# A new order within the iteration of a two-layer modulated-convolution kernel on one Trainium2 core

## What was changed

TensorE's order in an iteration was composition v, part of the dense product, first convolution, dense, composition u, dense, composed convolution, dense, transposes, dense. It becomes v, first convolution, a few matmuls of the dense product, u, most of the dense product, composed convolution, the rest of the dense product (and in the second layer the ranks), transposes. Only the last iteration of the second layer keeps the transposes inside the dense product.

- The sums of both batches of the first convolution go to one bank (`comp_ps[1]`), ahead of its other products, and both are told of together (`p_acc` by 2). The other products wait for `turned_low` of the pair before, which reads the same banks.
- The transposes of a batch are taken out of PSUM by one copy of 512 columns on ScalarE and one subtraction on VectorE, where it was 384 and 128 each. The dense product waits for both.
- ScalarE: `f_high` ahead of `y_high`, `t_high` between the two; `gate_exp` behind both `x_take`; `w2_high` and `prep` ahead of `sum_scaled`.
- VectorE: `f_low` and `t_low` ahead of `prep_behind_v`; `w2_low` ahead of `conv_out`; `ffn_result` ahead of `turned_low`.

The openings of both layers are adapted in the same sense (not shown). Lines "..." mark what is left out.

```diff
@@ -105,7 +105,7 @@
         u_ps = comp_ps[1][:, 0:7 * C].rearrange("p (s c) -> p s c", c=C)
-        m_ps = [b[:, 0:QL] for b in comp_ps]
+        m_ps = [comp_ps[1][:, h * QL:(h + 1) * QL] for h in range(2)]
...
@@ -697,7 +697,7 @@
-        act.wait_ge(s["p_acc"], halves(j, h))
+        act.wait_ge(s["p_acc"], halves(j, 1))
         nc.scalar.activation(sig[:, h, 0:HL:2], m_ps[h], ACT.Copy,
...
@@ -712,12 +712,12 @@
-    def t_high(j):
+    def t_high(j, h):
+        act.wait_ge(s["g_made"], 2 * j + h + 1)
+        nc.scalar.copy(tw[h][:, 0, :, 0, :], t_f[h][:, :, :]).then_inc(s["t_hi"], 1)
+    def t_sides(j):
         for h in range(2):
-            act.wait_ge(s["g_made"], 2 * j + h + 1)
-            nc.scalar.copy(tw[h][:, 0, :, 0, :], t_f[h][:, :, :]).then_inc(s["t_hi"], 1)
-        for h in range(2):
             act.wait_ge(s["t_lo"], 2 * j + h + 1)
...
@@ -730,10 +730,12 @@
         mix_scaled(j, 1)
+        f_high(j)
         y_high(j, 0)
-        f_high(j)
+        t_high(j, 0)
         y_high(j, 1)
-        t_high(j)
+        t_high(j, 1)
+        t_sides(j)
...
@@ -742,17 +744,22 @@
-    def turned_high(j, first=False):
-        for part, ks in enumerate((slice(0, 6), slice(6, 8))):
-            if part and not first:
-                act.wait_ge(s["ffn_acc"], len(BLOCKS[ly["lora"]]) * j)
-            for h in range(2):
-                if part:
-                    act.wait_ge(s["ct_ready"], 4 * j + h + 1)
-                else:
-                    act.wait_ge(s["ct_acc"], 2 * j + h + 1)
-                nc.scalar.copy(ct_h[:, ks, h, :],
-                               conv_ps[h][:, :].rearrange("p (k o) -> p k o", o=C)[:, ks, :]).then_inc(s["ct_hi"], 1)
+    def turned_high(j, last=False):
+        if last and ly["lora"]:
+            for part, ks in enumerate((slice(0, 6), slice(6, 8))):
+                for h in range(2):
+                    if part:
+                        act.wait_ge(s["ffn_acc"], len(BLOCKS[True]) * j)
+                        act.wait_ge(s["ct_ready"], 4 * j + h + 1)
+                    else:
+                        act.wait_ge(s["ct_acc"], 2 * j + h + 1)
+                    nc.scalar.copy(ct_h[:, ks, h, :], conv_ps[h][:, :].rearrange("p (k o) -> p k o", o=C)[:, ks, :]
+                                   ).then_inc(s["ct_hi"], 1)
+            return
+        for h in range(2):
+            act.wait_ge(s["ct_acc"], 2 * j + h + 1)
+            nc.scalar.copy(ct_h[:, :, h, :],
+                           conv_ps[h][:, :].rearrange("p (k o) -> p k o", o=C)).then_inc(s["ct_hi"], 2)
...
@@ -835,24 +848,24 @@
             y_high(j, 1)
+        x_take(j, 0, last)
+        x_take(j, 1, last)
         if ly["lora"]:
             gate_exp(j - 1)
-        x_take(j, 0, last)
-        x_take(j, 1, last)
         if last and not ly["lora"]:
             act.wait_ge(layers[1]["s"]["base_ready"], 2)
             w2_high(layers[1], 0)
+        elif not composed and not last:
+            w2_high(ly, j + 1)
+        if step is not None:
+            prep(step)
         sum_scaled(j, 0)
-        if not composed and not last:
-            w2_high(ly, j + 1)
         x_next(j, 0, last)
         sum_scaled(j, 1)
-        if step is not None:
-            prep(step)
         x_next(j, 1, last)
         if ly["lora"]:
             zt_out(j - 1)
-        turned_high(j)
+        turned_high(j, last)
...
@@ -1333,10 +1346,10 @@
         mix_out(j, 1)
+        f_low(j)
+        t_low(j)
         if step is not None:
             prep_behind_v(step)
-        f_low(j)
-        t_low(j)
...
@@ -1348,12 +1361,21 @@
-    def turned_low(j, part):
-        ks = (slice(0, 6), slice(6, 8))[part]
+    def turned_low(j, last=False):
+        if last and ly["lora"]:
+            for part, ks in enumerate((slice(0, 6), slice(6, 8))):
+                for h in range(2):
+                    dve.wait_ge(s["ct_hi"], 4 * j + 2 * part + h + 1)
+                    v.tensor_tensor(ct_l[:, ks, h, :], conv_ps[h][:, :].rearrange("p (k o) -> p k o", o=C)[:, ks, :],
+                                    ct_h[:, ks, h, :].bitcast(F32), ALU.subtract).then_inc(s["ct_ready"], 1)
+                if not part:
+                    for e in range(len(BLOCKS[True])):
+                        ffn_result(ly, j - 1, e)
+            return
         for h in range(2):
-            dve.wait_ge(s["ct_hi"], 4 * j + 2 * part + h + 1)
-            v.tensor_tensor(ct_l[:, ks, h, :], conv_ps[h][:, :].rearrange("p (k o) -> p k o", o=C)[:, ks, :],
-                            ct_h[:, ks, h, :].bitcast(F32), ALU.subtract).then_inc(s["ct_ready"], 1)
+            dve.wait_ge(s["ct_hi"], 4 * j + 2 * h + 2)
+            v.tensor_tensor(ct_l[:, :, h, :], conv_ps[h][:, :].rearrange("p (k o) -> p k o", o=C),
+                            ct_h[:, :, h, :].bitcast(F32), ALU.subtract).then_inc(s["ct_ready"], 2)
...
@@ -1466,16 +1487,16 @@
             prep_behind_t(step)
-        conv_out(j, 0)
         if last and not ly["lora"]:
...
             w2_low(ly, j + 1)
+        conv_out(j, 0)
         conv_out(j, 1)
-        turned_low(j, 0)
-        for e in range(len(BLOCKS[ly["lora"]])):
-            ffn_result(ly, j - 1, e)
-        turned_low(j, 1)
+        if not (last and ly["lora"]):
+            for e in range(len(BLOCKS[ly["lora"]])):
+                ffn_result(ly, j - 1, e)
+        turned_low(j, last)
...
@@ -1637,15 +1658,15 @@
-    s, begin, late = ly["s"], 2 if opens else 0, 0 if opens else CHUNKS - 2
+    s, begin = ly["s"], 2 if opens else 0
     for i in range(lo, hi):
...
             if not e:
-                pe.wait_ge(s["ct_ready"], 4 * j + 2)
+                pe.wait_ge(s["ct_ready"], 4 * j + (2 if opens else 4))
             pe.wait_ge(s["ffn_out"], block_outs(ly, j, e))
-        if k == late and not e and not part:
+        if opens and not k and not e and not part:
             pe.wait_ge(s["ct_ready"], 4 * j + 4)
...
@@ -1774,26 +1795,32 @@
-    def stage_mix(j, h, first=False):
-        pe.wait_ge(s["x_ready"], halves(j, h))
-        if not first:
-            pe.wait_ge(s["ct_ready"], 4 * j)
-        elif ly["lora"]:
-            pe.wait_ge(layers[0]["s"]["ct_ready"], 4 * NPAIR)
+    def stage_mix(j, first=False):
         w = [(w1_h[:, i * P:(i + 1) * P], w1_l[:, i * P:(i + 1) * P]) for i in range(3)]
...
         def sums():
-            if not h:
-                pe.wait_ge(s["v_ready"], 2 * j + 2)
-            three(m_ps[h], *w[2], o_h[h][:, mid], o_l[h][:, mid], True, True).then_inc(s["p_acc"], 1)
+            for h in range(2):
+                pe.wait_ge(s["x_ready"], halves(j, h))
+                last = three(m_ps[h], *w[2], o_h[h][:, mid], o_l[h][:, mid], not h, True)
+            last.then_inc(s["p_acc"], 2)
+        def crosses(h):
+            pe.wait_ge(s["x_ready"], halves(j, h))
+            if not first:
+                pe.wait_ge(s["ct_ready"], 4 * j if type(j) is int else 4 * j + 2 * h - 2)
+            elif ly["lora"]:
+                pe.wait_ge(layers[0]["s"]["ct_ready"], 4 * NPAIR)
+            three(conv_ps[h][:, 0:QL], *w[0], d_h[h][:, 0, mid], d_l[h][:, 0, mid], True, True)
+            three(conv_ps[h][:, QL:2 * QL], *w[1], d_h[h][:, 1, mid], d_l[h][:, 1, mid], False, True
+                  ).then_inc(s["conv_acc"], 1)
...
             sums()
-        three(conv_ps[h][:, 0:QL], *w[0], d_h[h][:, 0, mid], d_l[h][:, 0, mid], True, True)
-        three(conv_ps[h][:, QL:2 * QL], *w[1], d_h[h][:, 1, mid], d_l[h][:, 1, mid], False, True).then_inc(s["conv_acc"], 1)
+        crosses(0)
+        crosses(1)
         if late:
...
@@ -1912,54 +1936,52 @@
         stage_v(j)
-        ffn(ly, j - 1, 0, 9)
-        stage_mix(j, 0)
-        stage_mix(j, 1)
-        ffn(ly, j - 1, 9, 12)
+        stage_mix(j)
+        ffn(ly, j - 1, 0, 3)
         stage_u(j)
-        ffn(ly, j - 1, 12, 33)
+        ffn(ly, j - 1, 3, 36)
         stage_conv(j, 0)
         stage_conv(j, 1)
-        ffn(ly, j - 1, 33, 39)
+        ffn(ly, j - 1, 36, 48)
         stage_turn(j)
-        ffn(ly, j - 1, 39, 48)
         if step is not None:
...
         ffn(ly, 0, 18, 21, True)
-        stage_mix(1, 0)
-        stage_mix(1, 1)
+        stage_mix(1)
         ffn(ly, 0, 21, 24, True)
         stage_u(1)
         pe.wait_ge(s["fw_ready"], 2 * CHUNKS)
-        ffn(ly, 0, 24, 44, True)
+        ffn(ly, 0, 24, 40, True)
         stage_conv(1, 0)
         stage_conv(1, 1)
-        ffn(ly, 0, 44, 46, True)
+        ffn(ly, 0, 40, 48, True)
         stage_turn(1)
-        ffn(ly, 0, 46, 48, True)
-    def body_lora(j, composed=False):
+    def body_lora(j, composed=False, last=False):
         if not composed:
...
             pe.wait_ge(s["f_dve"], 2 * j + 2)
-        ffn(ly, j - 1, 0, 13)
-        stage_mix(j, 0)
-        stage_mix(j, 1)
-        ffn(ly, j - 1, 13, 17)
+        stage_mix(j)
+        ffn(ly, j - 1, 0, 4)
         if not composed:
             stage_u(j)
-        ffn(ly, j - 1, 17, 49)
+        ffn(ly, j - 1, 4, 54)
         stage_conv(j, 0)
```

(37 more changed lines are left out.)

## The computation

```python
# layer 0 and layer 1, each: _cond (four modulated convolutions), then _ffn. x: (64, 64, 1024)
def _layer(x, style, w, b, mw, mb, typ):              # K = 3, C = 64
    s = style @ mw.T + mb
    weight = SCALE * w * s[:, None, :, None]
    demod = lax.rsqrt(jnp.sum(weight * weight, axis=(2, 3)) + EPS)
    weight = weight * demod[:, :, None, None]
    if typ == 'same':
        out = jax.vmap(_conv_same)(x, weight) + b[None, :, None]
    elif typ == 'upsample':
        out = jax.vmap(_conv_up)(x, weight.transpose(0, 2, 1, 3)) + b[None, :, None]
        out = _blur(out, 2.0 * blur_k, (1, 1))
    elif typ == 'downsample':
        out = jax.vmap(_conv_down)(_blur(x, blur_k, (2, 2)), weight) + b[None, :, None]
```

```python
# _L0_ffn: jnp.einsum('bsd,ed->bse', x, identity)
# _L1_ffn:
y = jnp.einsum('bth,oh->bto', x, W_base) + b_base
z = jnp.einsum('bth,erh->bter', x, lora_A[active])
contribs = jnp.einsum('bter,eor->bteo', z, lora_B[active]) * SCALING
logits = (jnp.einsum('bth,eh->bte', x, router_W) + router_b)[..., active]
alpha = jax.nn.softmax(jnp.log(domain_prior[active] + EPS) + logits / GAMMA, axis=-1)
return y + jnp.einsum('bteo,bte->bto', contribs, alpha)
# both: x = x + ffn(cond(x))
```

## Baseline

| | value |
|---|---|
| median of three runs | 1544.16 us |
| profiled execution, its own time | 1543.98 us |
| its span, from first to last instruction | 1542.2 us |
| mean granted TensorE clock (share of 2.4 GHz) | 0.993 |
| TensorE matmuls (PE) | 1448.2 us busy, 94% |
| VectorE (DVE) | 1107.2 us busy, 72% |
| ScalarE (ACT) | 877.4 us busy, 57% |
| GpSimd (POOL) | 839.6 us busy, 54% |
| DMA | 94 GB/s mean; the load of x lands 7.8 us after its issue (median), at most 8.8 |

### Its profile

One profiled execution on the slowest core, in us unless ns is written; L12 is line 12 of the kernel. 1 busy time (PEld: TensorE's weight loads), 2 busy tenths in 40 slices (PEclk: granted clock), 3 DMA queues, 4 the chain that ended last, 5 costly groups with the idle time before them and its releaser, 6 DMA issues.

```text
span 1542.2 us, 29163 instructions
## 1 busy us (share of the span) xinstructions
PE 1448.2 (94%) x9235; PEld 1326.7 (86%) x9235; DVE 1107.2 (72%) x2291; ACT 877.4 (57%) x2070; POOL 839.6 (54%) x928
## 2 busy tenths in 40 slices
PE   6799999999999999999989999999999999999999
PEld 4688888888888888888779898998988989989888
DVE  7677667766676666666776877777778778777785
ACT  5465566566655666565555655555556556555552
POOL 4265556565655565655525655555556546555561
PEclk9899999999999999999999999999999999999999
DMA  6144423442343333433432332332433323323321
GB/s 148 42 113 110 110 84 83 114 111 78 88 110 97 82 95 109 109 108 89 139 101 83 81 109 60 103 105 59 109 87 76 109 70 93 108 56 109 96 67 69
DMA packets 56637, 145.16 MB, mean 94 GB/s; under 512 B 19365, under 2 KB 21861, under 8 KB 56586
## 3 DMA queue, kind: packets, MB, share of 16 engines
q1 hardware_dynamic: 55928, 144.19, 34.6%
q10 hardware_dynamic: 658, 0.30, 0.1%
HBM read 110.92 MB, written 33.55 MB: 94 GB/s over the span
## 4 chain that ended last, share of the span: by engine, by line
PE 41%; DVE 28%; issue 18%; POOL 10%; ACT 1%; DVEq 1%; DMA 0%; SPq 0%; POOLq 0%; ACTq 0%
PE bank L1651 17%; PE bank L1503 6%; PE bank L1505 6%; PE bank L1504 6%; DVE tw L1325 6%; DVE t_f L1322 5%; POOL d_l L408 4%; POOL d_f L404 3%; DVE tw L1329 3%; POOL o_l L409 2%; PE bank L1822 2%; DVE t_f L1317 2%; DVE w_l L1111 2%; DVE conv_buf L1348 2%; PE bank L1683 1%
## 5 line engine op out<-in xcount | busy, mean ns | idle before, releaser
L404 POOL TENSOR_TENSOR d_f<-sig 128x512 f32<-128x512 f32 x256 | 267.7, 1057 | 619.6 <-DVE sig L1311 412.6
L1651 PE MATMUL bank<-fw_h,ct_h 128*128 128x354 f32 (+2 forms) x1256 | 447.9, 357 | 2.1 <-DVE ct_l L1355 1.4
L1651 PE MATMUL bank<-fw_l,ct_h 128*128 128x354 f32 (+2 forms) x1256 | 445.5, 355 | 0.0
L1651 PE MATMUL bank<-fw_h,ct_l 128*128 128x354 f32 (+2 forms) x1256 | 441.8, 352 | 0.0
L408 POOL TENSOR_TENSOR d_l<-d_f,d_h 128x512 fp32r<-128x512 f32 x256 | 315.3, 1231 | 44.8 <-ACT d_h L669 44.5
L1651 PEld LDWEIGHTS bank<-fw_h,ct_l 128*128 128x128 f32 x1256 | 236.3, 188 | 22.3
L1651 PEld LDWEIGHTS bank<-fw_h,ct_h 128*128 128x128 f32 x1256 | 236.1, 188 | 18.4 <-issue 1.6
L1651 PEld LDWEIGHTS bank<-fw_l,ct_h 128*128 128x128 f32 x1256 | 238.2, 190 | 15.2
L409 POOL TENSOR_TENSOR o_l<-sig,o_h 128x256 fp32r<-128x256 f32 x256 | 220.0, 859 | 0.0
L754 ACT CAST ct_h<-bank 128x384 fp32r<-128x384 f32 x252 | 86.9, 375 | 176.0 <-PE bank L1822 68.7
L669 ACT CAST d_h<-d_f 128x512 fp32r<-128x512 f32 x256 | 158.7, 620 | 0.0
(11 more groups left out here) (256 smaller groups left out, 3288.4 us busy)
## 6 DMA issues: line engine op xcount, KB each, us to landing
xraw<-in_x_dram SPq DMA_DIRECT2D x32, 512.0 KB, 6.3
xres<-in_x_dram SPq DMA_DIRECT2D x32, 512.0 KB, 4.0
x_dram<-xout SPq DMA_DIRECT2D x32, 512.0 KB, 2.9
xraw<-x_dram SPq DMA_DIRECT2D x32, 512.0 KB, 6.4
xres<-x_dram SPq DMA_DIRECT2D x32, 512.0 KB, 4.4
xraw<-in_x_dram SPq DMA_DIRECT2D x32, 511.5 KB, 7.8
xraw<-x_dram SPq DMA_DIRECT2D x32, 511.5 KB, 7.8
out_dram<-xout SPq DMA_DIRECT2D x31, 512.0 KB, 2.9
```

What stands on the lines that cost most here:

```text
L404: return nc.gpsimd.tensor_tensor(d_f[h][:, :, :], m0, m1, ALU.subtract)
L1651: last = mm(ffn_ps[e][:, 0:cols.stop - cols.start], ctf((ct_h, ct_h, ct_l)[part], k), (fw_h, fw_l, fw_h)[part][:, k, cols], start=k == beg ...
```

## A guess before measuring

TensorE bounds, with stalls behind late VectorE results. Removing them gives 56.6 (second layer), 4.5 (first layer, pairs 23 to 31), 19 (pairs 2 to 22) and 0 (seam, openings), together 80 off 1543.98: 1464 us, range 1455 to 1494.

## On the chip

The kernel now needs 5.3% less time.

The changed kernel takes 1462.36 us in the median of four runs (1460.0 to 1465.1), the kernel before beside it 1545.01: the ratio is 0.9465, with a 95% interval of 0.9446 to 0.9485. The profiled execution took 1460.0 us, its span 1458.2, at a mean granted clock of 0.998.

The account below looks back on a forecast made before the run.

Parts of the forecast that it names:

- (1): TensorE's wait for `t_ready` ahead of the composed convolution: met with 1.5 us or more to spare, so the stall goes.
- (2): Wait for zcat ahead of the transpose of z: zcat ends U + 11.4, TensorE arrives U + 12.4; 1.0 us spare, worst 0.3.
- rival A: VectorE and GpSimd collide more, `t_low` instructions waiting 0.9 us each, zcat late by 0.8 x 29 = 23 us: 1487; chance 0.17.
- (3): Wait for `conv_out` ahead of the transposes: ready at U + 14.7, at worst 15.3, transposes start at U + 15.9; met.
- (4): New wait of `crosses` for `turned_low` ahead of the first convolution: met with 0.15 and 0.2 us, the thinnest cover.
- Rival B: The `turned_low` or next-pair x cover fails by 0.3 to 0.5 us in 59 iterations: 1482 to 1494; chance 0.15.
- Pairs 2 to 22: First-layer iterations with preparation steps: 29.0 us over the dense price, 7.4 TensorE's preparation, 21.6 stalls, of which 19 go.
- the step with table loads: Preparation step with two table loads on ScalarE ahead of `mix_scaled`: keeps some 2 us of stall, u having lost cover.
- (5): The sums' wait for x of the next pair, from GpSimd's last `o_l`: met with 1.2 us, first layer 0.5.
- (6): SyncE's load of x: issued V + 3.0, landed V + 10.8, wanted by `x_take` V + 11.7; met with 0.9 us.
- Rival D: Late landings of the load of x hold ScalarE's exponential and VectorE's queue; slower kernel, 1572 at 13.5 us landings; chance 0.04.
- (7): First convolution's sums in one bank: the first `mix_scaled` waits 0.36 us more, the second is earlier; effect nothing.

Follow-up runs that it names:

- e5: The changed kernel with 9 or 13 dense matmuls put back between v and the first convolution: 1569.62 us, 1.0169 of the kernel before.
- e4: The changed kernel with second-layer transposes inside the dense product from pair 1 on, copies in two parts, first convolution waiting for both batches: 1479.41 us, 0.9578.
- e1: The changed kernel with written-out iterations (first layer's pairs 2 to 21, second's pair 31) waiting for each batch's copies apart: 1455.79 us, 0.9427.
- e6: The changed kernel with the first convolution's sums in two banks again, one shared with v's output, so waiting for `v_low`: 1593.99 us, 1.0325.
- e3: The changed kernel with the first layer's opening in its old order: 1465.11 us, 0.9486 of the kernel before.
- a0_after: The changed kernel run again without edits, as base of the follow-up runs: 1462.62 us, 0.947 of the kernel before.

## Looking back

### Why the prediction was right, and where not

The prediction was 1464 us, with 1455 to 1494 for the range; the median is 1462.36. The forecast, TensorE dense in both layers, is the case that came. V, U and T are, as in the prediction, the start of v, the end of u and the start of the transposes.

- **The second layer** was right in mechanism and size: 21.68 us against 21.69, 56.7 against 56.6. The close agreement is partly chance: v costs 0.08 more than I had (the start-up behind the transposes, which I had kept for the end of the range), and as much is gained in small amounts that I hadn't priced: 0.03 in the sums, 0.06 between the transpose of z and the dense product, 0.02 in the transposes.
- **(1)** held: the last `t_low` work ends at 1215.4, the convolution starts at 1216.21, without idle time. The slack is 0.8, though, not 1.5: the last subtraction and the last copy of `t_low` were slower than I took them (next point).
- **(2)** and rival A: zcat ends at 1218.84, U + 10.8, before the 11.4 that I worked out and 1.7 ahead of the transpose of z. The collisions of rival A did come, in other places. The last subtraction of `t_low` took 1.50 us instead of 0.63, while GpSimd's `d_l` of 1212.25 ran, and the last copy 1.05 instead of 0.62, while its `o_l` of 1213.77 ran; zcat's first copy took 0.18 instead of 1.05. The Trainium skill (SBUF — State Buffer, section "SBUF: two separate sides") has this as a lock that the engine that starts first holds for its whole instruction; the trace agrees at both copies, since `o_l` had started 0.56 us before the one and `d_f` (1259.74) 0.04 us before the other. Rival A priced the first half of this move and not the second: it added 0.9 us each to the two `t_low` instructions (0.87 and 0.43 came) and left zcat its own waits. These went (1.05 to 0.18 and 0.91 to 0.19), while the last TENSOR_SCALAR of `gates` ahead of it, beside `d_f`, took 0.98 instead of 0.23. Zcat's own waits, now gone, are 1.6 us, about all of the 1.7 that it has to spare. The prediction did not work the phase out, so that this cover is met so well is in part luck; in e5 the phase is another, and zcat is late. The rows of before for the two that the earlier trace rows lacks:

```profile
1256.69 0.63 DVE L1325 TENSOR_TENSOR tw<-t_f,tw 128x448 fp32r<-128x448 f32 x1
...
1259.29 0.23 DVE L1379 TENSOR_SCALAR gate<-gate 128x4 f32<-128x4 f32 x1
```

- **(3)** held: `conv_out` ends at 1221.74 (1221.27 + 0.47), the transposes start at 1224.00. e4 shows that it holds with the transposes 12 dense matmuls and the ranks (2.4 us) earlier too.
- **(4)** held by the predicted size: copies of 590 and 686 ns against 0.59 and 0.69, `turned_low` at T + 2.07 and T + 2.67 (1204.39 and 1204.99) against T + 2.09 and 2.75, and `crosses(0)` at T + 2.31. **One step failed**, though the total came out right. It is in the reading of the code: I worked out the wait per batch, as the loops have it, and not the other arm of the same line, which in the 20 written-out iterations waits for both. There the second batch's copy, at T + 2.67, stands against T + 2.31. The first convolution took 2.73 us instead of 2.15 wherever no preparation of TensorE stood ahead. e1 measures 6.8 us for it. Rival B had this form, at 0.3 to 0.5 in each of 59 iterations; it came at 0.6 in eleven (0.9 in one of them).
- **Pairs 2 to 22**: 16.5 against 19, the sum of that 7 lost and of some 5 gained, since the plain iteration of the first layer takes 20.48 us and not 20.72 (21 x 0.24). Some 1.5 of the 16.5 us is luck of the clock in the profiled execution of before: behind a wait of 1.96 us at 261.56 its composed convolution took 5.89 us instead of 4.40, at a granted clock of 0.66. Preparation on TensorE was 7.4 us as predicted, and the step with table loads kept 2.0, as predicted.
- **The first layer's plain iteration** gives 0.66 us (21.14 to 20.48) where I had 0.50; pairs 23 to 31 give 0.70 each because the last of them gives 1.05. The 48 dense matmuls, cut in three runs instead of five, take 11.12 us and not 11.70 (0.58, of which 0.40 was the stall that I counted), the composed convolution 4.30 and not 4.42, the sums and transposes 0.05 less; v gives 0.08 back. I had priced one stall and not the whole iteration.
- **(5)** and **(6)** held in the loops (pair 2 waits once for `o_l`, 0.58 us). The last `o_l` ends at 1223.71, 2.2 ahead of the second batch's sums. The load's second issue at 1206.17 is V + 3.05 (predicted 3.0), and `x_take` starts at 1215.17, U + 7.14, between my bounds; no DMA is among its releasers. Rival D had no price to pay.
- **(7)** was right only as far as it went. "Nothing" is what one bank costs; what it allows I did not say: without it the first convolution can't stand behind v, and the change loses 131 us (e6). Likewise e5. With either of these two parts undone the rest of the change is slower than the kernel before (1.0325 and 1.0169).
- **Opening**: 6.4 in the profiled execution against 1, and 3.0 to 6.4 over the traces of the changed opening; 2.5 of it perhaps by e3, the rest not explained. The table's sum, 84, is 4 above the predicted 80. The opening gives 5.4 and pairs 23 to 31 give 1.8 more than predicted, pairs 2 to 22 give 2.5 less: the errors cancel in part.

### What to carry to other kernels

Price the bounding engine by the distance between starts in a dense stretch, take every longer distance as a stall, and list for each wait of the new order what is ready when: that sum gave 80 us where 82 came. Before a reorder, try the numbers of independent matmuls ahead of each wait in the old order; here that alone gave 46 us. Read both arms of every wait that depends on how the iteration is written, and wait per buffer: the same line costs 0.6 us an iteration if it waits for both batches.

### What was unexpected of the hardware

- The first matmul behind transposes, or behind a wait, starts a stream slower: v takes 0.79 us behind transposes and 0.71 behind dense matmuls, in nearly all iterations.
- A stall of about 2 us can cost more than itself. In e6 the clock was at its lower level for a while behind 11 of the 61 waits (0.8 to 1.5 us each), in a0_after and in the kernel before once each (1.5 us). Equal stalls of other iterations and of other runs were not followed by it.
- The opening, with the same code, took 47.21 to 50.19 us in the traces, at granted clocks of 0.82 to 0.93.
- The collisions of VectorE and GpSimd move from one operation to another when phases move, and their total moves too. VectorE is busy 15.98 us in an iteration of the second layer instead of 18.08, of which the merged copies out of PSUM explain 0.3; in the first layer it is busy 14.61 us instead of 13.82.
